# A message-passing kernel whose three node parts visit each pair of blocks further behind its producer

## The edit

The lags of the steps in the three loops change, and the order of the steps in some. First part: VectorE's copy of the turned rows and ScalarE's evacuation go from two pairs behind to three. Second part: on ScalarE the root is taken last in the turn and for pair j, the normalization for j - 2, the copy for j - 3 and the evacuation for j - 4. Third part: the evacuation comes right after the copy, VectorE's statistics and ScalarE's root are for j - 3, the normalization for j - 4, and scale and output for j - 5. At the start a square root is taken from a constant; the memsets come ahead of the weights; the second weight matrix is turned after the first part; the weights land in another buffer, and GpSimd's first gather waits for its second turn.

```diff
@@ -143,7 +143,7 @@
...
         block_f = sb("block_f", [P, NB])
-        w_nat = sring[:, 0:4, :].rearrange("p (m k) d -> p m k d", m=2)
+        w_nat = gring[:, 0:4, :].rearrange("p (m k) d -> p m k d", m=2)
         wb_t = sb("wb_t", [P, KH, D])
...
@@ -162,6 +162,7 @@
...
         sign = sb("sign", [P, 2])
+        root_warm = sb("root_warm", [P, 1])
         cols = sb("cols", [P, 2, 6])
...
@@ -416,6 +417,7 @@
...
             pool.wait_ge(edges_loaded, 16 * 5)
+            pool.wait_ge(wt_turned, 2)
             for n in range(NBATCH):
...
@@ -481,8 +483,9 @@
...
             act.wait_ge(consts_ready, 2)
-            act.wait_ge(wt_ready, 2)
-            for j in range(NP + 2):
+            act.activation(root_warm[:, :], ln_eps[:, 0:1], ACT.Sqrt)
+            act.wait_ge(wt_ready, 1)
+            for j in range(NP + 3):
                 if live(j):
...
@@ -493,8 +496,8 @@
...
                     last.then_inc(p_norm, 1)
-                if live(j - 2):
-                    u = j - 2
+                if live(j - 3):
+                    u = j - 3
                     act.wait_ge(p_product, u + 1)
...
@@ -578,17 +581,9 @@
...
             act.wait_ge(fix_stored[0], 16)
-            for j in range(NP + 3):
-                if live(j - 1):
-                    root(n_stat[0], n_root[0], j - 1, 0)
+            for j in range(NP + 4):
                 if live(j - 2):
                     u = j - 2
-                    act.wait_ge(n_turned[0], u + 1)
-                    if u >= RING:
-                        act.wait_ge(n_product[0], u - RING + 1)
-                    act.activation(flat(ring(rows_t, u)), tp[u % 2][:, 0:len(blocks(u)) * D], ACT.Copy).then_inc(n_copied[0], 1)
-                if live(j - 1):
-                    u = j - 1
                     act.wait_ge(n_ln[0], u + 1)
...
@@ -597,8 +592,16 @@
...
                     u = j - 3
+                    act.wait_ge(n_turned[0], u + 1)
+                    if u >= RING:
+                        act.wait_ge(n_product[0], u - RING + 1)
+                    act.activation(flat(ring(rows_t, u)), tp[u % 2][:, 0:len(blocks(u)) * D], ACT.Copy).then_inc(n_copied[0], 1)
+                if live(j - 4):
+                    u = j - 4
                     act.wait_ge(n_product[0], u + 1)
                     act.activation(flat(pair(a_sb, u)), mm[u % 2][:, 0:len(blocks(u)) * D], ACT.Copy).then_inc(n_evac[0], 1)
+                if live(j):
+                    root(n_stat[0], n_root[0], j, 0)
 
...
@@ -621,34 +624,34 @@
...
                     act.activation(flat(ring(rows_t, u)), tp[u % 2][:, 0:len(blocks(u)) * D], ACT.Relu).then_inc(n_copied[1], 1)
+                if live(j - 2):
+                    u = j - 2
+                    act.wait_ge(n_product[1], u + 1)
+                    if u >= RING:
+                        act.wait_ge(n_scaled, u - RING + 1)
+                    act.activation(flat(ring(rows_n, u)), mm[u % 2][:, 0:len(blocks(u)) * D], ACT.Relu).then_inc(n_evac[1], 1)
                 if live(j - 3):
-                    u = j - 3
+                    root(n_stat[1], n_root[1], j - 3, 1)
+                if live(j - 4):
+                    u = j - 4
                     act.wait_ge(n_ln[1], u + 1)
...
                     last.then_inc(n_norm[1], 1)
-                if live(j - 2):
-                    u = j - 2
-                    act.wait_ge(n_product[1], u + 1)
-                    if u >= RING:
-                        act.wait_ge(n_scaled, u - RING + 1)
-                    act.activation(flat(ring(rows_n, u)), mm[u % 2][:, 0:len(blocks(u)) * D], ACT.Relu).then_inc(n_evac[1], 1)
-                if live(j - 2):
-                    root(n_stat[1], n_root[1], j - 2, 1)
 
...
             pe.wait_ge(const_made, 4)
-            for m in range(2):
-                pe.wait_ge(wdiff_made if m == 0 else theta_loaded, 1 if m == 0 else 32)
-                if m == 1:
-                    pe.wait_ge(wt_ready, 1)
+            def turn_weights(m):
                 for k in range(KH):
...
                 last.then_inc(wt_turned, 1)
+
+            pe.wait_ge(wdiff_made, 1)
+            turn_weights(0)
 
...
@@ -671,7 +674,7 @@
...
 
-            pe.wait_ge(wt_ready, 2)
+            pe.wait_ge(wt_ready, 1)
             for j in range(NP + 2):
...
@@ -686,6 +689,8 @@
...
 
+            pe.wait_ge(p_copied, NP)
+            turn_weights(1)
             pe.wait_ge(gate_diag[0], 1)
...
@@ -707,8 +712,8 @@
...
             pe.wait_ge(rows_loaded, 16 * 7)
-            pe.wait_ge(p_copied, NP)
             pe.wait_ge(p_evac, NP)
+            pe.wait_ge(wt_ready, 2)
             for u, unit in enumerate(UNITS):
...
@@ -809,19 +814,22 @@
...
             dve.memset(ln_eps[:, 1:2], OUT_EPS).then_inc(consts_ready, 1)
-            dve.wait_ge(theta_loaded, 32)
-            dve.tensor_tensor(w_nat[:, 1], w_nat[:, 1], w_nat[:, 0], ALU.subtract).then_inc(wdiff_made, 1)
             dve.memset(src_t, PAD).then_inc(records_padded, 1)
...
             dve.memset(b2_pick[:, :], 0.0)
-            for m, tile in enumerate((wb_t, wa_t)):
+
+            def keep_weights(tile, m):
                 dve.wait_ge(wt_turned, m + 1)
...
                 last.then_inc(wt_ready, 1)
+
+            dve.wait_ge(theta_loaded, 32)
+            dve.tensor_tensor(w_nat[:, 1], w_nat[:, 1], w_nat[:, 0], ALU.subtract).then_inc(wdiff_made, 1)
+            keep_weights(wb_t, 0)
 
...
@@ -864,6 +872,8 @@
...
                     last.then_inc(p_stat, 1)
+
+            keep_weights(wa_t, 1)
 
...
@@ -1154,41 +1164,41 @@
...
 
-            for j in range(NP + 4):
+            for j in range(NP + 5):
+                if live(j - 4):
+                    inverse_of(n_root[1], n_inverse[1], j - 4)
                 if live(j):
...
                         .then_inc(n_comb[1], 1)
+                if live(j - 4):
+                    shift_by_mean(n_inverse[1], n_ln[1], j - 4)
                 if live(j - 3):
-                    inverse_of(n_root[1], n_inverse[1], j - 3)
-                if live(j - 4):
-                    u = j - 4
+                    u = j - 3
+                    dve.wait_ge(n_evac[1], u + 1)
+                    for t in blocks(u):
+                        last = sums_of(rows_n[:, t % (2 * RING), :], t)
+                    last.then_inc(n_stat[1], 1)
+                if live(j - 5):
+                    u = j - 5
                     dve.wait_ge(n_norm[1], u + 1)
...
                 if live(j - 3):
-                    shift_by_mean(n_inverse[1], n_ln[1], j - 3)
-                if live(j - 2):
-                    u = j - 2
-                    dve.wait_ge(n_evac[1], u + 1)
-                    for t in blocks(u):
-                        last = sums_of(rows_n[:, t % (2 * RING), :], t)
-                    last.then_inc(n_stat[1], 1)
-                if live(j - 4):
-                    u = j - 4
-                    dve.wait_ge(n_scaled, u + 1)
-                    dve.tensor_tensor(flat(ring(rows_h, u)), flat(ring(rows_h, u)), flat(pair(x_sb, u)), ALU.add)\
-                        .then_inc(n_out, 1)
-                if live(j - 2):
-                    u = j - 2
+                    u = j - 3
                     dve.wait_ge(n_stat[1], 2 * u + 1)
...
                     last.then_inc(n_stat[1], 1)
+                if live(j - 5):
+                    u = j - 5
+                    dve.wait_ge(n_scaled, u + 1)
+                    dve.tensor_tensor(flat(ring(rows_h, u)), flat(ring(rows_h, u)), flat(pair(x_sb, u)), ALU.add)\
+                        .then_inc(n_out, 1)
 
...
```

## The program it belongs to

```python
h = jnp.maximum(_layernorm(x), 0.0)
e = relu((h[dst] - h[src]) @ theta_w.T + theta_b + h[src] @ phi_w.T + phi_b)
x = x + where(isfinite(segment_max(e, dst)), segment_max(e, dst), 0.0)
h = jnp.maximum(_layernorm(x), 0.0)
aggr = segment_sum(edge_weight[:, None] * h[dst], src) + (1.0 + eps) * h
g = maximum(maximum(aggr @ W1 + b1, 0.0) @ W2 + b2, 0.0)
x = x + (g - mean(g)) * scale * rsqrt(var(g) + 1e-10) + offset
```

## Baseline

| | before |
|---|---|
| median of three (us) | 4321.81 (4320.32 to 4322.27) |
| profiled execution (us) | 4321.98 |
| its span (us) | 4320.2 |
| POOL busy in the span | 72% |
| DVE busy | 61% |
| ACT busy | 37% |
| PE busy | 25% |
| chain that ended last | POOL 53%, issue 26%, DVE 11%, DMA 6%, PE 2%, ACT 2% |

### Profiler output for the unedited kernel

How to read it: one execution, slowest core, us unless ns; L and a number is a source line. 1 busy time by engine, 2 the same in 40 slices (tenths; PEclk the granted TensorE clock), 3 DMA queues, 4 the chain that set the end, 5 groups by cost and what they waited for, 6 DMA issues and landing times.

```text
span 4320.2 us, 22002 instructions
## 1 busy us (share of the span) xinstructions
PE 1080.8 (25%) x2805; PEld 585.1 (14%) x2805; DVE 2615.2 (61%) x4998; ACT 1615.4 (37%) x3461; POOL 3105.0 (72%) x3261
## 2 busy tenths in 40 slices
PE   4333434343343331000151212112121121000016
PEld 3111212222121111000030000000000000000014
DVE  4798777877878777777664444444444444433335
ACT  3333333333333332222264444444444444333324
POOL 1677777777777777777667777777777777777762
PEclk9655565555555555555575555555555555555557
DMA  5566666666666666666656666666666666666653
GB/s 153 163 210 206 204 207 210 206 206 209 201 211 208 203 210 206 208 207 206 199 181 209 210 211 208 212 209 211 210 208 212 207 212 211 208 211 208 211 170 100
DMA packets 304605, 869.68 MB, mean 201 GB/s; under 512 B 66150, under 2 KB 100363, under 8 KB 304457
## 3 DMA queue, kind: packets, MB, share of 16 engines
q0 software_dynamic: 155712, 425.70, 33.8%
q1 hardware_dynamic: 144969, 439.28, 28.0%
q10 hardware_dynamic: 3776, 3.31, 0.2%
HBM read 436.81 MB, written 431.21 MB: 201 GB/s over the span
## 4 chain that ended last, share of the span: by engine, by line
POOL 53%; issue 26%; DVE 11%; DMA 6%; PE 2%; ACT 2%; DVEq 0%; POOLq 0%; SPq 0%; ACTq 0%
POOL gring L466 32%; POOL gring L424 21%; DMA gring<-table_b,src_i 6%; DVE sring L1036 4%; DVE valbuf L1020 2%; DVE valbuf L1024 2%; PE partner L660 1%; ACT sring L481 1%; PE found L655 1%; DVE bn L828 0%; ACT rows_n L629 0%; DVE sring L1171 0%; DVE sring L1086 0%; DVE x_sb L1092 0%; DVE swap L1005 0%
## 5 line engine op out<-in xcount | busy, mean ns | idle before, releaser
L424 POOL DMA_INDIRECT gring<-table_b,src_i x1564 | 1513.0, 967 | 578.7 <-issue 442.7
L466 POOL DMA_INDIRECT gring<-table_hw,keybuf x1564 | 1479.1, 946 | 492.6 <-issue 474.9
L1036 DVE SCALAR_TENSOR_TENSOR sring<-sring,keep,gring 128x256 f32<-128x256 f32 x1564 | 750.8, 480 | 394.3 <-DMA gring<-table_b,src_i 363.2
L700 PE MATMUL found<-listf,pick 128*128 128x512 f32 (+1 forms) x784 | 516.3, 808 | 1379.8 <-DVE pick L895 1204.8
L1128 DVE SCALAR_TENSOR_TENSOR sring<-sring,valbuf,swap 128x256 f32<-128x256 f32 x780 | 375.0, 481 | 595.2 <-ACT swap L610 572.3
L610 ACT ACTIVATE swap<-gring,valbuf 128x256 f32<-128x256 f32 x780 | 325.3, 462 | 587.1 <-DMA gring<-table_hw,keybuf 587.1
L1128 DVE SCALAR_TENSOR_TENSOR sring<-sring,valbuf,partner 128x256 f32<-128x256 f32 x392 | 188.4, 481 | 533.4 <-ACT side_mm L610 526.4
L700 PEld LDWEIGHTS found<-listf,pick 128*128 128x128 f32 x784 | 203.6, 287 | 1716.0 <-DVE pick L895 1236.2
L527 ACT ACTIVATE partner<-keybuf 128x832 f32<-128x832 f32 (+3 forms) x173 | 149.2, 863 | 752.6 <-DVE keybuf L1014 629.8
L610 ACT ACTIVATE partner<-gring,valbuf 128x256 f32<-128x256 f32 x392 | 171.0, 468 | 601.9 <-DMA gring<-table_hw,keybuf 601.9
L531 ACT ACTIVATE valbuf<-valbuf 128x1664 f32<-128x1664 f32 x171 | 271.6, 1588 | 290.6 <-DVE valbuf L1024 290.6
(11 more groups left out here) (169 smaller groups left out, 1659.5 us busy)
## 6 DMA issues: line engine op xcount, KB each, us to landing
states<-sring SPq DMA_DIRECT2D x782, 512.0 KB, 3.0
gring<-table_b,src_i POOLq DMA_INDIRECT x1564, 2.9
gring<-table_hw,keybuf POOLq DMA_INDIRECT x1564, 3.1
table_b<-rows_n SPq DMA_DIRECT2D x24, 256.0 KB, 2.1
table_hw<-a_sb SPq DMA_DIRECT2D x24, 256.0 KB, 3.0
out_x<-sring SPq DMA_DIRECT2D x24, 256.0 KB, 2.1
x_sb<-in_x SPq DMA_DIRECT2D x6, 896.0 KB, 10.2
gring<-states,last_i POOLq DMA_INDIRECT x98, 2.8
```

The source lines that it names most:

```text
L424: pool.indirect_dma_start(gring[:, k % (SLOTS * BATCH), :], None, table_b, bass.IndirectOffsetOnAxis(ap=src_i[:, k:k + 1], axis=0)).then_i ...
L466: pool.indirect_dma_start(gring[:, k % (SLOTS * BATCH), :], None, table_hw, bass.IndirectOffsetOnAxis(ap=idx1[:, k:k + 1], axis=0)).then_i ...
L700: pe.matmul(found[q % 2][:, 0:w], pick[:, t % 2, :], listf[:, lo:lo + w], start=True, stop=True)\
L1036: dve.scalar_tensor_tensor(sring[:, k % (SLOTS * BATCH), :], sring[:, (k - 1) % (SLOTS * BATCH), :], keep0[:, k:k + 1], gring[:, k % (SLOT ...
```

## Timing with the edit

The edit saved 2.2% of the run time.

| | before | after |
|---|---|---|
| median (us) | 4322.04 (4320.32 to 4323.68, 4 runs) | 4227.44 (4226.94 to 4229.66, 4 runs) |
| profiled execution (us) | 4321.98 | 4229.66 |
| its span (us) | 4320.2 | 4227.8 |

The time fell by 94.6 us; the ratio is 0.9782, with a 95% interval of 0.9765 to 0.9799. The prediction was 4250 us with a range down to 4234: the direction is right, the size too small by 23 us.

A forecast was written before the change was run, and what follows sets the result against it. The prediction took GpSimd's gathers to bound the whole kernel, with the change acting on the three node parts: 4321.8 - 40 (first part) - 33 (third) + 1 (second) = 4250 us, range 4234 to 4270.

The forecast's parts named there:

- TensorE's time per pair: First part: a pair's transposes and products need 2.38 us, so TensorE becomes the limit at about 2.5 us a pair.
- the time per pair left in the third: Third part: 4.52 us less VectorE's wait of 1.75 leaves 2.8 us a pair, say 3.0 with semaphores.
- The ring of the first part: First part: ScalarE and TensorE wait for each other; evacuating three pairs behind breaks this, 24 x 1.56 = 37 us.
- The 3 us for a slow TensorE: First and third part: some 3 us taken off each gain while TensorE is still slow at the start.
- the prediction's rival: First and third part: TensorE stays slow, about 4.5 us a pair if products double; ends near 4330 us; within 0.2%, 0.03.
- The start: Start of the first part: statistics begin by about 10 instead of 16.34, table load out of the way; 6 us more.
- the allowance: First part: some 3 us taken off the forecast gain while TensorE is still slow.
- The third part: Third part: evacuation ahead of root and normalization ends VectorE's wait; 36 us less 3 for a slow TensorE, 33 us.
- the 3 us for the clock: Third part: 3 us taken off the forecast gain for a slow TensorE at the start.
- The second part: Second part: no gain, GpSimd's two gathers take 2.5 us at least, VectorE nearly full; longer lag may cost 1 to 2 us.

## Review

### Why the prediction named the cause and missed the size

The main cause of the 94.6 us is that ScalarE's evacuation of the products no longer stands in a ring with its own root and normalization. Opening that ring and the shorter one behind it in the first part (ScalarE's evacuation and VectorE's copy three pairs behind, all else as before) was worth 48.9 us; moving the evacuation ahead of the normalization in the third part, with the lags as before, was worth 39.4 us. The two act in different stretches, and together they make 88 of the 94.6 us. The prediction's error lies in the sizes of three terms: TensorE's time per pair in the first part, the time per pair left in the third, and 3 us taken off in each of the two for a slow TensorE.

- **The ring of the first part.** The prediction said that evacuation, root and normalization on ScalarE and the products on TensorE wait for each other in a circle, that evacuating three pairs behind breaks it, and that TensorE paces the part from then on. That held: with the transposes doubled in the changed kernel the steady interval between pairs grew from 2.17 to 2.60 us, all of the added work. What the prediction didn't say is that VectorE's copy forms a second ring, though it did count the copy's lag in: with the evacuation's lag alone the steady interval fell from 4.23 only to 2.97 us, with both lags to 2.17.
- **TensorE's time per pair: the step that failed.** The prediction took a pair's cost from the start of its first transpose to the end of its last product, 2.38 us, and rounded it up to 2.5. Back to back the pairs come every 2.17 us, and with the two lags alone every 2.10 us on the mean of 24 intervals, as the last pairs are closer. The 2.38 us was the length of one pair with an empty engine on either side, and a length is not an interval: 24 x (2.5 - 2.10) = 10 us, of which 3 are the rounding. The Trainium skill, in "TensorE: Matmul & The Clock Gate", section "Step-by-step: what each phase is for", says that the drain of one matmul overlaps the fill of the next, so that a stream costs less per matmul than a single one; the trace fits that, as far as the modelled ends of matmuls in the records show it: after the change a pair's products begin at 53.59 and are shown until 55.48, while the next pair's transposes start at 55.31.
- **The 3 us for a slow TensorE** didn't appear in either part, and neither did the prediction's rival, by which TensorE stays slow and nothing is gained. In the first part a pair's eight products took 3.62 us before the first write at 19.49 and 1.89 us from 20.02 on (timeline after):

```profile
15.84 3.62 PE L663 MATMUL partner<-wb_t,gring 128*128 128x256 f32 x8
...
20.02 1.89 PE L663 MATMUL partner<-wb_t,gring 128*128 128x256 f32 x8
```

  In the third part the granted clock was 0.52 from 4142 to 4154, with TensorE busy for 6.58 of these 12 us, and 1.00 from there on, and the first write came at 4153.5, 29.1 us after the last gather, as before the change (29.2). Nor is a faster clock the cause of the gain there: before the change VectorE's statistics came 4.57 us apart in a pair whose four transposes took 1.11 us, and 4.56 us in the next, where they took 0.66 (timeline before; the statistics ahead of these rows started at 4239.16):

```profile
4241.30 1.11 PE L655 MATMUL found<-ident,sring 128*128 128x128 f32 x4 [0.73 <-DVE sring L1162]
...
4243.73 0.75 DVE L828 BATCH_NORM_STATS2 bn<-rows_n 128x6 f32<-128x256 f32 x2 [1.75 <-ACT rows_n L637]
...
4245.86 0.66 PE L655 MATMUL found<-ident,sring 128*128 128x128 f32 x4 [0.27 <-DVE sring L1162]
...
4248.29 0.75 DVE L828 BATCH_NORM_STATS2 bn<-rows_n 128x6 f32<-128x256 f32 x2 [1.75 <-ACT rows_n L637]
```

- **The start.** The prediction gave the statistics 6 us, from 16.34 to about 10. They started at 9.89, and the first write came at 19.5, 7.2 us earlier than with the two lags alone (26.7). Only 3.7 us of that reached the first gather, at 76.6 instead of 80.3. While x and the edge lists come in, ScalarE waits for stores to free its ring of rows, as the timeline after shows:

```profile
28.45 0.60 ACT L504 ACTIVATE rows_n<-partner 128x512 f32<-128x512 f32 x1 [0.41 <-PE partner L663]
33.04 0.60 ACT L504 ACTIVATE rows_n<-partner 128x512 f32<-128x512 f32 x1 [2.83 <-DMA table_b<-rows_n]
36.12 0.60 ACT L504 ACTIVATE rows_n<-partner 128x512 f32<-128x512 f32 x1 [1.32 <-DMA table_b<-rows_n]
```

  So the first part gave 53.2 us instead of 40: 10 more from the interval, 3 from the allowance, and 2.6 because the two lags also brought the first write forward, from 29.3 to 26.7; 2.3 less from the start.

- **The third part.** The prediction took VectorE's wait of 1.75 us off the interval of 4.52, which leaves 2.8 us, and then made it 3.0 for semaphores. Moving the evacuation alone, with the lags as before, gave close to that: 2.95 us a pair in steady state and 2.91 on the mean, (4269.3 - 4199.4) / 24. The step that failed here is that the sum left out the rest of the change in this part, the longer lags and VectorE's new order: with them the mean is 2.63 us and the steady interval 2.72, with VectorE busy 10.00 of 10 us. 24 x (3.0 - 2.63) = 9 us, plus the 3 us for the clock, less 2.4 us by which the drain, from the last write of the products to the end, grew (4311.5 to 4320.2 before, 4216.7 to 4227.8 after). The gain was 43.1 us instead of 33.
- **The second part.** The prediction gave it nothing, with 1 to 2 us of drain. It takes 102.4 us instead of 101.4, at the same 2.70 us a pair. What holds it there was not tested.

The sum: 72 us were forecast and 94.6 came. In the first and third part the terms were 40 and 33 us, and 53.2 and 43.1 were measured; the rest of the kernel took 4 us more, where 1 was forecast. The load of ScalarE's function table that the constant's square root brings forward stood at 17.64 before the change, between the first moments and the first root, and took 1.28 us. "ScalarE: Activation LUTs" of the Trainium skill, section "What ACT_TABLE_LOAD costs", has about 1283 ns for it, and the trace shows 1283 ns, now at 0.75 us while the weights are still coming in:

```profile
L486 ACT ACT_TABLE_LOAD  x1: 1283/1283/1283, 0.8 to 0.8; - x1
```

### What to carry to other kernels

Where several in-order queues pass a tile around, follow the wait of each engine to what the releasing engine did just before; if the chain comes back to the first engine, no single queue need be slow, and a lag or an order can free all of them, down to the busiest one. Then cost that busiest engine by its interval in a stretch where it never waits, and ask of each lag in the change what it adds to the new order: in the third part the order alone left 2.95 us a pair, and with the longer lags it was 2.72. Two rings may lie behind one another: one lag was worth 30 us, the other no clear gain, both 49.

### What the runs showed beside it

Starting earlier moves the stores into the time of the loads. Two rows of the table of stretches (length, busy us of the engines, clock, DMA share, GB/s), first of the changed kernel and then of the kernel with only the first part's two lags changed, each from about 6 us before the first write, show it: with the early start the DMA engines are full and ScalarE waits 4.1 us in all for stores; with the late start they are not, and it waits for none. The loads themselves come no later: from 14 to 34 the late start shows a share of 1.00 too. The first six stores took 9.9 us to land (median) with the early start and 3.4 with the late one. That the loads hold the stores up is read from these traces and wasn't tested by itself.

```profile
14.00:34.00 20.00, 18.69 (x88) 15.57 (x87) 11.79 (x52) 11.91 (x28) 6.56 (x12) 1.00 1.06 300
```

```profile
20.00:40.00 20.00, 18.54 (x93) 15.97 (x94) 14.87 (x64) 14.60 (x34) 6.55 (x12) 1.00 0.79 223
```

The first edge stage took 1990.2 us instead of 1988.2, but that is within what it varies by: in the kernels that leave this stage as it was it took from 1985.1 us (only the evacuation moved ahead in the third part) to 1990.1 (only the evacuation's lag in the first). What does stand out is its first gather. In the two kernels in which the second weight matrix is turned after the first part, the changed one and the one with the transposes doubled, that gather takes 2.33 and 2.34 us instead of 1.03, and VectorE's first fold comes 8.0 and 8.1 us after its start instead of 6.7. VectorE's preparations now run later against it, one of them (75.66 to 77.45 in the changed kernel) beside that gather. That these preparations are the cause wasn't tried.
